# Attention and routed experts on one core: the weighted combination on VectorE and GpSimd, and a second PSUM bank for turned rows

**Profile.** The page is one execution under the profiler, slowest core; times in us unless marked ns, Lnnn a source line. Parts: engine busy times, 40 slices in busy tenths (PEclk is TensorE's granted clock), DMA queues, the critical chain, the costliest instruction groups (busy, mean ns, idle before and its releaser), DMA issues.

```text
span 180.7 us, 4562 instructions
## 1 busy us (share of the span) xinstructions
PE 166.7 (92%) x1649; PEld 120.4 (67%) x1649; DVE 125.3 (69%) x345; ACT 90.5 (50%) x184; POOL 95.3 (53%) x158
## 2 busy tenths in 40 slices
PE   7989999799999997989999999849999999699992
PEld 2458888555567665666666666637888886588881
DVE  1885987879695788886769976447988887323041
ACT  5686102042177866767854355435867676531000
POOL 6333755396068342378888750793276767660000
PEclk9999999999999999999999999999999999999999
DMA  4993258759101985406326626033255222236733
GB/s 108 343 389 83 80 127 161 115 142 164 50 1 44 158 273 180 148 5 188 123 75 187 178 100 179 30 106 126 92 164 187 88 88 89 89 116 190 277 104 130
DMA packets 20112, 24.73 MB, mean 137 GB/s; under 512 B 3115, under 2 KB 17435, under 8 KB 19963
## 3 DMA queue, kind: packets, MB, share of 16 engines
q1 hardware_dynamic: 17243, 19.17, 38.6%
q0 software_dynamic: 1872, 5.11, 7.9%
q10 hardware_dynamic: 976, 0.17, 0.5%
HBM read 13.04 MB, written 12.12 MB: 139 GB/s over the span
## 4 chain that ended last, share of the span: by engine, by line
PE 79%; DVE 12%; issue 3%; ACT 2%; DMA 2%; POOL 1%
PE ps L1201 10%; PE ps L1147 8%; PE ps L1329 7%; PE ps L1280 6%; PE ps L1378 6%; PE ps L1215 6%; PE ps L1157 4%; PE ps L1188 4%; PE ps L1509 4%; PE ps L1367 4%; PE ps L1348 4%; PE ps L1391 3%; PE ps L1287 2%; PE ps L1233 2%; PE ps L1226 2%
## 5 line engine op out<-in xcount | busy, mean ns | idle before, releaser
L634 ACT ACTIVATE p_t<-ps 128x768 f32<-128x768 f32 x32 | 25.8, 807 | 22.6 <-PE ps L1215 22.6
L517 POOL DMA_INDIRECT yt<-p_t,token_row x23 | 22.1, 963 | 16.0 <-ACT p_t L725 12.3
L1201 PE MATMUL ps<-qk 32*128 32x128 f32 (+1 forms) x256 | 29.6, 348 | 0.0
L1215 PE MATMUL ps<-qk 32*128 32x256 f32 (+1 forms) x256 | 29.5, 347 | 0.0
L474 POOL TENSOR_SCALAR_AFFINE_SELECT p_t<-p_t 128x512 f32<-128x512 f32 x24 | 15.3, 650 | 17.2 <-ACT p_t L634 17.0
L1215 PEld LDWEIGHTS ps<-qk 32*128 32x128 f32 x256 | 21.8, 184 | 2.7 <-issue 1.7
L818 DVE TENSOR_REDUCE top<-ps 128x2 f32<-128x256 f32 x32 | 13.5, 423 | 12.2 <-PE ps L1201 11.7
L819 DVE TENSOR_REDUCE top<-ps 128x2 f32<-128x512 f32 x32 | 21.8, 681 | 0.0
L1201 PEld LDWEIGHTS ps<-qk 32*128 32x128 f32 x256 | 16.7, 185 | 6.8 <-issue 6.8
L511 POOL DMA_INDIRECT xs<-xn,dest x16 | 15.7, 981 | 4.2 <-issue 4.2
L1083 DVE TENSOR_TENSOR work<-ps,work 88x512 f16<-88x512 f32 (+1 forms) x16 | 10.6, 664 | 9.0 <-ACT work L713 9.0
(11 more groups left out here) (181 smaller groups left out, 322.7 us busy)
## 6 DMA issues: line engine op xcount, KB each, us to landing
work<-xs SPq DMA_DIRECT2D x11, 256.0 KB, 2.7
xs<-zero SPq DMA_DIRECT2D x3, 768.0 KB, 4.0
scratch<-work SPq DMA_DIRECT2D x8, 256.0 KB, 4.9
qk<-scratch SPq DMA_DIRECT2D x16, 128.0 KB, 4.3
p_t<-yt SPq DMA_DIRECT2D x4, 512.0 KB, 5.5
w<-in_w SPq DMA_DIRECT2D x1, 1584.0 KB, 9.1
out<-xin SPq DMA_DIRECT2D x4, 256.0 KB, 2.1
flat<-in_w SPq DMA_DIRECT2D x1, 832.0 KB
```

Source lines behind the costliest of these rows:

```text
L517: pool.indirect_dma_start(yt[:, :], bass.IndirectOffsetOnAxis(ap=token_row[:, first_block(n) + i:first_block(n) + i + 1], axis=0), y_s[:, ...
L634: act.activation(p_t[:, u % RING, i:i + 2, 0:SPARE], ps[:, 4 + i:6 + i, 0:SPARE], ACT.Exp, scale=HD ** -0.5).then_inc(exp_done, 1)
L1201: mm = pe.matmul(ps[:, i, s * P:s * P + (s + 1) * P], qk[r, b, 0, g, s * P:(s + 1) * P], qk[r, b, 1, g, 0:(s + 1) * P], start=False, stop= ...
L1215: mm = pe.matmul(ps[:, 4 + i, s * SEQ:s * SEQ + (2 - s) * P], qk[r, b, 1, g, s * P:(s + 1) * P], qk[r, b, 0, g, s * P:], start=(s == 0 and ...
```

**Timings so far.**

| what | value |
|---|---|
| time, median of three runs | 182.45 us (182.41 to 184.58) |
| the profiled execution | 182.5 us, span 180.7 us |
| busy, share of the span | PE 166.7 us (92%), VectorE 125.3 (69%), ScalarE 90.5 (50%), GpSimd 95.3 (53%) |
| chain that ended last | PE 79%, VectorE 12%, issue 3%, ScalarE 2%, DMA 2%, GpSimd 1% |
| `back` loads, four of 512 KB | 5.5 us from issue to landing (median) |
| output stores, four of 256 KB | 2.1 us from issue to landing (median) |

**Reference program.**

```python
xn = _layernorm(x)
scores = sqrt(softplus(xt @ gate_w.T)); _, idx = top_k(scores + gate_b, 2)
cw = einsum('tk,tke->te', take_along_axis(scores, idx), one_hot(idx, E))
for e in range(8):
    y = y + _expert(xt, w1[e], w2[e], w3[e], cw[:, e])   # (cw * silu(xt w1) * (xt w3)) @ w2
z = _expert(xt, sw1, sw2, sw3)
out = x + attention(xn) @ Wo + bo + y + z
```

**Change tried.** Routed unit 1's rows are turned into bank 1 and not bank 4, ahead of unit 0's up projection; unit 2's turning no longer waits for the split of unit 1. The shared units' hidden rows go to banks 4 and 5 in turn, and their turning waits for the split two units back. The output projection of a shared unit (`project`) stands ahead of the down projection of the unit before. The diagonal matrices and the 32 matmuls with them are gone: VectorE adds each shared bank to `xin` as soon as its down projection is done, then adds `cw * back` per tile for three of the four pairs of tiles, and GpSimd does the pair 2.

```diff
-            for c in range(2 * TILES):
-                pool.tensor_scalar(weights_on[:, c, :], id_f[:, :], cw[:, c:c + 1], None, ALU.mult).then_inc(weights_set, 1)
             pool.wait_ge(inverse_done, 1)
             for n in range(PAIRS):
                 pool.wait_ge(ys_read, n + 1)
                 results(n)
+            pool.wait_ge(y_done, POOL_PAIR + 1)
+            pool.wait_ge(back_in[POOL_PAIR], 16)
+            for n in range(2):
+                for t in (2 * POOL_PAIR, 2 * POOL_PAIR + 1):
+                    c = n * TILES + t
+                    pool.tensor_scalar(back[:, 2 * t + n, :], back[:, 2 * t + n, :], cw[:, c:c + 1], None, ALU.mult).then_inc(folded_in, 1)
+                pool.wait_ge(folded_in, 3 * n + 2)
+                mixed = back[:, 4 * POOL_PAIR:4 * POOL_PAIR + 4, :].rearrange("p (t n) d -> p n t d", n=2)[:, n]
+                ins = pool.tensor_tensor(xin[:, 2 * POOL_PAIR:2 * POOL_PAIR + 2, :], xin[:, 2 * POOL_PAIR:2 * POOL_PAIR + 2, :], mixed, ALU.add)
...
+            ins.then_inc(combined[POOL_PAIR], 1)
...
# ScalarE
             x_high(0)
+            x_high(1)
             if ORDER[0][0] == ROUTED:
                 tanh(0)
-            x_high(1)
...
# VectorE
+            def combine(f):
+                dve.wait_ge(y_done, f + 1)
+                dve.wait_ge(back_in[f], 16)
+                for t in (2 * f, 2 * f + 1):
+                    for n in range(2):
+                        c = n * TILES + t
+                        ins = dve.scalar_tensor_tensor(xin[:, t, :], back[:, 2 * t + n, :], cw[:, c:c + 1], xin[:, t, :],
+                                                       ALU.mult, ALU.add)
+                        if n == 0:
+                            step(ins)
+                ins.then_inc(combined[f], 1)
...
+            x_low(1)
             attended_last(2)
             if ORDER[0][0] == ROUTED:
                 gated(0)
-            x_low(1)
             for w in range(UNITS - 1):
                 x_low(w + 2)
                 gated(w + 1)
                 h_low(w)
                 if w == 0:
                     attended_last(3)
+                if w >= 1 and ORDER[w - 1][0] == SHARED:
+                    add_up(w - 1)
             h_low(UNITS - 1)
-            for f in range(TILES // 2):
-                add_up(f)
+            add_up(UNITS - 2)
+            combine(0)
+            combine(1)
+            add_up(UNITS - 1)
+            combine(3)
...
# TensorE
-                if n:
-                    pe.wait_ge(xr_low, n)
+                if n >= 2:
+                    pe.wait_ge(xr_low, n if n > 2 else 1)
...
-                if w >= 1:
+                if kind == SHARED:
+                    pe.wait_ge(hl_done, w - 1)
+                    pe.wait_ge(xr_low, PAIRS)
+                elif w >= 1:
                     pe.wait_ge(hl_done, w)
...
             x_turned(0)
+            x_turned(1)
             pe.wait_ge(att_done, UNITS_A - 2)
             rows_back(UNITS_A - 2, lambda s: ps[:, 7, SEQ + s * P:SEQ + (s + 1) * P])
             if ORDER[0][0] == ROUTED:
                 up(0)
-            x_turned(1)
...
+                if w < UNITS and ORDER[w][0] == SHARED:
+                    project(ORDER[w][1])
                 down(w - 1)
-            pe.wait_ge(weights_set, 2 * TILES)
-            for f in range(TILES // 2):
-                pe.wait_ge(back_in[f], 16)
-                for i in range(2):
-                    t = 2 * f + i
-                    for n in range(2):
-                        mm = pe.matmul(ps[:, f, i * DIM:(i + 1) * DIM], weights_on[:, n * TILES + t, :], back[:, 2 * t + n, :],
-                                       start=False, stop=(n == 1), skip_group_check=True)
-                mm.then_inc(summed, 1)
```

More of the change, by code:

```diff
@@ L36 @@
 AHEAD = 4
+POOL_PAIR = 2
 RING = 3
@@ L180, in moe_attention_block @@
         hp = work[0:HR, words:words + 8 * P].bitcast(FP16).rearrange("p (r m k n t) -> p r m k n t", r=2, m=2, k=2, n=2)
-        weights_on = qk[:, 0, :, :, :].rearrange("p m g t -> p (m g t)").rearrange("p (c q) -> p c q", q=P)
         y_s = p_t[:, 2, :, :].rearrange("p i t -> p (i t)")[:, 0:YS * 2 * DIM].rearrange("p (r n d) -> p r n d", r=YS, n=2)
@@ L284, in moe_attention_block @@
         ys_read = sem("ys_read")
-        combined = sem("combined")
+        combined = [sem(f"combined{f}") for f in range(TILES // 2)]
+        folded_in = sem("folded_in")
+        cw_done = sem("cw_done")
         th_done = sem("th_done")
@@ L289, in moe_attention_block @@
         h_done = sem("h_done")
-        cw_done = sem("cw_done")
-        weights_set = sem("weights_set")
-        summed = sem("summed")
+        y_done = sem("y_done")
         stored = sem("stored")
@@ L320, in shared_to, with rows_bank, turned_bank @@
             return sum(kind == SHARED for kind, _ in ORDER[:w + 1])
+        def rows_bank(n):
+            return 1 if n == 1 else 4
+        def turned_bank(w):
+            return 4 if ORDER[w][0] == SHARED and w % 2 == 0 else 5
         def y_free(engine, w):
@@ L419, in _ @@
             for f in range(TILES // 2):
-                sp.wait_ge(combined, f + 1)
+                sp.wait_ge(combined[f], 1)
                 sp.dma_start(ov[:, 2 * f:2 * f + 2, :], xin[:, 2 * f:2 * f + 2, :]).then_inc(stored, 16)
@@ L557, in _ @@
             assert sent >= 2 * TILES
-            pool.wait_ge(cw_done, 1)
-            pool.wait_ge(s1_ready, 2 * UNITS_A)
-            pool.wait_ge(s2_ready, 2 * UNITS_A)
-            for c in range(2 * TILES):
-                pool.tensor_scalar(weights_on[:, c, :], id_f[:, :], cw[:, c:c + 1], None, ALU.mult).then_inc(weights_set, 1)
             pool.wait_ge(inverse_done, 1)
@@ L566, in _ @@
                 results(n)
+            pool.wait_ge(cw_done, 1)
+            pool.wait_ge(y_done, POOL_PAIR + 1)
[8 more added lines that the diff above has]
+                if n == 0:
+                    ins.then_inc(folded_in, 1)
+                    pool.wait_ge(folded_in, 3)
+            ins.then_inc(combined[POOL_PAIR], 1)
         @block.scalar
@@ L688, in x_high @@
                 act.activation(parts_s[:, w % 2, 0, :, 0:nb, :],
-                               ps[:, 4, :].rearrange("p (k n t) -> p k n t", k=KT2, n=2)[:, :, 0:nb, :],
+                               ps[:, rows_bank(n), :].rearrange("p (k n t) -> p k n t", k=KT2, n=2)[:, :, 0:nb, :],
                                ACT.Copy, scale=XSCALE).then_inc(xr_high, 1)
@@ L713, in h_high @@
                 act.activation(hp[:, w % 2, 0, :, 0:nb, :],
-                               ps[0:HR, 5, :].rearrange("p (k n t) -> p k n t", k=2, n=2)[:, :, 0:nb, :],
+                               ps[0:HR, turned_bank(w), :].rearrange("p (k n t) -> p k n t", k=2, n=2)[:, :, 0:nb, :],
                                ACT.Copy).then_inc(hh_done, 1)
@@ L1056, in x_low @@
                 dve.scalar_tensor_tensor(parts_s[:, w % 2, 1, :, 0:nb, :],
-                                         ps[:, 4, :].rearrange("p (k n t) -> p k n t", k=KT2, n=2)[:, :, 0:nb, :], XSCALE,
+                                         ps[:, rows_bank(n), :].rearrange("p (k n t) -> p k n t", k=KT2, n=2)[:, :, 0:nb, :], XSCALE,
                                          parts_s[:, w % 2, 0, :, 0:nb, :], ALU.mult, ALU.subtract).then_inc(xr_low, 1)
@@ L1083, in h_low, with add_up @@
                 dve.tensor_tensor(hp[:, w % 2, 1, :, 0:nb, :],
-                                  ps[0:HR, 5, :].rearrange("p (k n t) -> p k n t", k=2, n=2)[:, :, 0:nb, :],
+                                  ps[0:HR, turned_bank(w), :].rearrange("p (k n t) -> p k n t", k=2, n=2)[:, :, 0:nb, :],
                                   hp[:, w % 2, 0, :, 0:nb, :], ALU.subtract).then_inc(hl_done, 1)
-            def add_up(f):
-                dve.wait_ge(summed, f + 1)
+            def add_up(w):
+                f = ORDER[w][1]
+                dve.wait_ge(down_ready, w + 1)
                 dve.tensor_tensor(xin[:, 2 * f:2 * f + 2, :], ps[:, f, :].rearrange("p (n d) -> p n d", n=2),
-                                  xin[:, 2 * f:2 * f + 2, :], ALU.add).then_inc(combined, 1)
+                                  xin[:, 2 * f:2 * f + 2, :], ALU.add).then_inc(y_done, 1)
+            def combine(f):
[6 more added lines that the diff above has]
+                                                       ALU.mult, ALU.add)
+                        if n == 0:
+                            step(ins)
+                ins.then_inc(combined[f], 1)
             dve.wait_ge(at_ready, 6)
@@ L1306, in x_turned @@
                         c = k * SEQ + i * P
-                        mm = pe.transpose(ps[:, 4, c:c + P], xs_s[:, n % XS, i, k * P:(k + 1) * P], id_f[:, :])
+                        mm = pe.transpose(ps[:, rows_bank(n), c:c + P], xs_s[:, n % XS, i, k * P:(k + 1) * P], id_f[:, :])
                 mm.then_inc(xr_ready, 1)
@@ L1347, in h_turned, with project @@
                         h = h32[:, w % 2, i, :] if kind == ROUTED else h_sh[:, n, i, :]
```

(18 more changed lines are left out.)

**Forecast.** TensorE set the old end; VectorE was to set the new one at 173.3 us, GpSimd just inside at 172.2. The end moves from 178.07, 4.8 us less: 182.45 less 4.8 is 177.7 us, range 176.2 to 179.8.

**Outcome.** Run time went down by 0.8%.

The changed kernel takes 181.84 us (median of 15 runs) against 183.09 us of the kernel before in the same comparison. The ratio is 0.992, with a 95% interval of 0.9894 to 0.9945. By the ratio that is 0.8%, about 1.5 us (the medians lie 1.25 us apart), where 4.8 us were forecast. The profiled execution took 182.14 us; its span is 180.4 us, against 180.7 us before. This execution was already 0.57 us behind the one before when VectorE wrote `token_row` (114.03 us against 113.47), ahead of all that the change touches.

A forecast was written before the change was run, and what follows sets the result against it.

The forecast's parts named there:

- The reordered units: Routed start and first shared units: earlier turning and removed waits were to give about 1.7 us and some 1.4 us.
- two waits by the shared units: Around the first shared units, two waits of about 0.6 us each were to go, some 1.4 us.
- VectorE's share: End of kernel: two sums of 0.69 us and twelve scaled adds, 5.6 us, from about 166.3 to 173.3 us.
- GpSimd's start: Combination at the end: GpSimd was to start from about 167.2 us, with loads landing from about 165 to 169.
- GpSimd's price: Pair 2's combination: four scalings of 0.548 us and two adds of 1.268 us, with waits about 5.0 us, ending 172.2.
- The closing: After the last computation: the store behind it was to stay as before, 2.6 us.
- The counter-case: End: no gain at the start, and SBUF sharing slows GpSimd to 10 us; time near 183.4 us; slower by over 2%: 0.04.
- a start that gives nothing: Routed start: counter-case condition that the expected gain of about 1.7 us there does not come.

**Why the prediction was wrong.**

The forecast was 177.7 us, 4.8 us less; the change brought a ratio of 0.992, about 1.5 us. The main cause is that one of four pairs of tiles was given to GpSimd, which became the last engine to finish and closes slowly: it computed until 176.89 us, and its closing drain ended at 180.2 us of a span of 180.4. With that pair on VectorE too, the kernel took 179.22 us against 181.84, and its span was 2.7 us shorter: 1.7 us by an earlier end of the computing, 1.0 by a shorter closing.

- **The reordered units: right.** 3.1 us were forecast (1.7 at the routed start, 1.4 at the first shared units). With the combination left on TensorE and all else changed, the same 7.07 us of combining matmuls started at 167.18 us and not 170.27, and the span fell from 180.7 to 177.6 us, a ratio of 0.9774 (medians 183.09 and 179.33 us). Of these 3.1 us, 1.5 stood already at the turning of unit 2 (119.97 us against 121.44). The forecast's two waits by the shared units, 0.62 us each, make 1.2 and not 1.4; the rest of the gain was 1.6. This part alone holds the whole gain.
- **VectorE's share: right for VectorE alone, 1.3 us short beside GpSimd.** The forecast had its two sums and twelve scaled adds (`xin += cw * back`) begin at 166.3 us and end at 173.3; they began at 166.44 and ended at 174.76, 8.3 us and not 7.0. In the run with all pairs on VectorE a scaled add took 0.48 us (sixteen of 476 to 485 ns) and four in a row 1.9. Beside GpSimd the last four took 3.23 us; the sum had put this blocking at nothing. One of them, begun at 172.05 us beside GpSimd's addition, lasted 1.57 us, and the addition kept its 1.26. The Trainium skill, SBUF — State Buffer, "Who interferes with whom", says that a VectorE instruction with two SBUF inputs contends with a GpSimd instruction that reads SBUF; by that rule, the trace agrees beside GpSimd's addition, as those scaled adds read `back` and `xin`. Beside one of GpSimd's scalings it does not: a scaled add begun at 171.53 us, in the middle of a scaling, kept its 0.48 us, and the scaling its 0.91.
- **The step that failed first: GpSimd's start.** The prediction let the loads land from 165 to 169 us and GpSimd start near 167.2. The load it waits for landed at 169.80 us, 7.01 us after its issue, and GpSimd started at 170.01, which is 2.8 us late. The issues began at 161.94 us, where 161.5 had been forecast. A start near 167.2 us fits the first issue plus the median of 5.5 us from issue to landing, but this is the third of four loads under way together: from 165 to 169 us the DMA engines were busy for 94% or more of each microsecond, and the kernel before already showed 4.1 us for the shortest landing and 8.1 for the longest.
- **GpSimd's price.** GpSimd's four scalings (`back *= cw`) were priced at 0.548 us by a row of the same size, but of another form: an addition and a multiplication in one instruction. The new ones do one multiplication. The nearest row of that form in the kernel before, the diagonal matrices, had 0.595 us for half the columns (the row below). The new scalings took 0.91 us undisturbed and 1.02 in the median beside VectorE. GpSimd's stretch of scalings and additions took 6.88 us where the forecast had 5.0, which is 1.9 us. In the form of two operations (times the weight, times 1.0) the stretch shrank to 5.15 us and the kernel to 180.5 us.

```profile
L562 POOL TENSOR_SCALAR qk<-id_f,cw 128x128 f32<-128x128 f32 x16 | 9.3, 595 | 7.1 <-PE ps L1215 7.1
```

- **The closing.** The forecast kept the 2.6 us from the last computation to the end, with a store as the last thing. Behind GpSimd it was 3.5 us, because of its drain, the instruction that closes its queue. Storing pair 3, which was ready first, ahead of pair 2 changed nothing (182.16 us): SyncE finished 0.8 us earlier and waited for the drain. With the stores in order SyncE was done only 0.2 us before the drain, so a quicker drain alone would by this profile gain no more than that 0.2 us (an estimate; no run shows it).
- **How the terms add up.** GpSimd was to end at 172.2 us and ended 4.7 us later (2.8 of the start, 1.9 of the price), 3.6 behind the 173.3 us at which VectorE was to set the end. With 0.9 us more of closing that is 4.5 us, the difference between the forecast span (180.7 less 4.8 is 175.9 us) and the measured one.
- **The counter-case.** The strongest way to a slower kernel named in the forecast was GpSimd at twice its rows, beside VectorE. Its direction held: 6.9 us for 5.0. But most of that was the form of the scaling, and only about 0.4 us of 1.9 the blocking (four times 0.912 us is 3.65, and 4.09 were measured). It was VectorE that lost by the blocking, and more so with the quicker scalings, when its last four scaled adds took 3.97 us. The other condition, a start that gives nothing, did not hold.
- **The loads as a bound.** Issuing GpSimd's load first let it start at 167.27 us, but VectorE then waited for its own loads and was held up beside GpSimd until 176.90 us: 181.34 us, hardly less. With all four pairs on VectorE and the loads in their old order the span was 177.7 us, so the late landing cost what it did only because GpSimd stood behind it.

What stays unmeasured is the new combination with the old order of units. Its worth is taken from the other half: on VectorE alone 179.22 us, on TensorE 179.33 us, both with the new order, no difference that these runs can tell.

**What to carry to other kernels.**

Work moved to an engine that had finished long ago also moves that engine's closing into the path: ask of each engine when it is done and how long its closing takes, not only of the one that computes last. Price an instruction by a row of its very form, and a group of loads by the landing of the one that is waited for, not by their median. When a change has two halves, run each half: here the reordering gave 3.1 us of span and the shared combination took 2.8 of them back.

**What the runs showed of the hardware.**

- GpSimd's closing drain ended 3.3 us after its last instruction, whether that was an addition (176.89 to 180.2 us in the changed kernel, 174.73 to 178.0 with scalings in two operations) or the issue of a scatter (161.49 to 164.8 us in the kernel before). VectorE's drain ended within about 0.1 us of its last scaled add (it began at 174.3 us and lasted 0.53; the add ended at 174.76).
- On GpSimd, multiplying 128x256 float32 by a scalar of each partition took 0.91 us with one operation in the instruction and 0.47 us with two, both with VectorE idle beside it.
- Where a scaled add of VectorE with both inputs in SBUF met GpSimd's addition, VectorE lost about 1 us (1.57 against 0.48 us; 1.48 with GpSimd's load issued first) and the addition 0 to 0.2 us (1.26 and 1.45 us). Beside a scaling of one operation, a scaled add begun at 171.53 us lost nothing, and neither did the scaling (0.48 and 0.91 us).
